# The first groups of an adaLN block: filter poles and first modulation rows on TensorE, statistics of group 0 first

### Which function is being tuned?

```python
mod = (silu(c) @ wmod).reshape(32, 6, 1, 128)          # sa, ca, ga, sb, cb, gb
ga, gb = (sign(g) * maximum(abs(g), 0.25) for g in (ga, gb))
h = layernorm(x) * (1 + ca) + sa                        # x is 32 x 256 x 128
# mixer
z = (rmsnorm(h) * pre_norm_w) @ in_proj_w.T             # 128 -> 384
x2, x1, v = split(causal_conv3(z) + short_b)            # depthwise, 3 taps
filt[d, t] = sum_n residues[d, n] * exp(log_poles[d, n] * t)   # 16 poles, t = 0..255
y = (causal_convolution(x1 * v, filt) + x1 * v * D_skip) * x2
y = y @ out_proj_w.T + h
y = y + (gelu(zm @ l1.T) * (zm @ l2.T)) @ l3.T          # zm = rmsnorm(y) * post_norm_w
x = x + ga * y
# feed-forward: two routed experts and a shared one
h = layernorm(x) * (1 + cb) + sb
out = x + gb * (routed(h) + shared(h))
```

### What was edited?

TensorE adds the poles: GpSimd multiplies the identity by each column of residues (a diagonal block for each pole), and 16 matmuls of such a block with the exponentials of a pole accumulate in bank 4, twelve ahead of phase 1 and four after step 2. The modulation rows of groups 0 and 1 are spread by matmuls whose stationary operand is one column of the identity, broadcast; VectorE reads them from banks 2 and 3. Tiles of x for group 0 are loaded second, and VectorE takes their statistics before the modulation rows. The weights of the projection are scaled after step 0, the other modulation rows (same operations) are made after step 1, and the filter and the gate columns after step 3. The transfers of wmod and of the time row are issued from ScalarE's queue, and two loads of x change places with other transfers. The exponentials lie in the middle Toeplitz tiles instead of the tile of x1 * v.

```diff
@@ -167,12 +167,13 @@
 
         wmod_at = FRONT * toep_w - 6 * P
         filt_at = wmod_at - 2 * length - HW
-        filt_r, time = (toep_front[:, filt_at + i * length:filt_at + (i + 1) * length] for i in range(2))
+        time = toep_front[:, filt_at + length:filt_at + 2 * length]
         filt_p = toep_front[:, wmod_at - HW:wmod_at]
         filt = filt_p[:, P - 1:P - 1 + length]
         assert filt_at >= (FRONT - 1) * toep_w
-        decay = [scratch[:, i * length:(i + 1) * length] for i in range(poles)]
-        mod_at = poles * length
+        decay = [toep_middle[:, i * length:(i + 1) * length] for i in range(poles)]
+        pole_diag = [toep_middle[:, poles * length + i * P:poles * length + (i + 1) * P] for i in range(poles)]
+        mod_at = 0
         mod_sb = scratch[0:batch, mod_at:mod_at + MOD * P]
         bias2 = scratch[0:batch, mod_at + MOD * P:mod_at + (MOD + 3) * P]
         sign = scratch[0:batch, mod_at + (MOD + 3) * P:mod_at + (MOD + 5) * P]
@@ -261,6 +262,10 @@
             for s in range(NG, NG + P1_LAG):
                 step(s, s % 2)
 
+        FIRST_MOD = (bank[2], bank[3])
+        pole_sum = bank[4][:, 0:length]
+        POLES_FIRST = 12
+
         def z_bank(n, odd_step, lag):
 
             return bank[(1, 5)[(odd_step + lag) % 2] + n]
@@ -353,24 +358,24 @@
                 sp.dma_start(dst, src).then_inc(S["rows_in"], 16)
 
             sp.dma_start(cst[:, :], setup[:, 0:setup_w - length]).then_inc(S["setup_in"], 16)
-            sp.dma_start(wmod_sb, wmod).then_inc(S["wmod_in"], 16)
-            sp.dma_start(time, setup[:, setup_w - length:]).then_inc(S["time_in"], 16)
+            sp.dma_start(res3[:, 0:TILES, :], x_tok[:, 0:TILES, :]).then_inc(S["x_first"], 16)
+            sp.dma_start(win_sb, win).then_inc(S["win_in"], 16)
             row_copies(bias2, 0, 3, batch)
             row_copies(taps_row, 3, 6, P)
-            sp.dma_start(win_sb, win).then_inc(S["win_in"], 16)
-            sp.dma_start(res3[:, 0:P1_LAG * TILES, :], x_tok[:, 0:P1_LAG * TILES, :]).then_inc(S["x_in0"], 16)
+            sp.dma_start(res3[:, TILES:P1_LAG * TILES, :], x_tok[:, TILES:P1_LAG * TILES, :]).then_inc(S["x_in0"], 16)
             sp.wait_ge(S["mod01_ready"], 1)
             sp.dma_start(mod_dram.ap()[:, 0:2 * P], mod_sb[:, 0:2 * P]).then_inc(S["mod01_out"], 16)
             sp.wait_ge(S["mod01_out"], 16)
             for s in range(2):
-                sp.dma_start(mod1[s][:, :], mod_rows(0, 2, s)).then_inc(mod1_in[s], 16)
-            sp.wait_ge(S["mod_ready"], 1)
-            sp.dma_start(mod_dram.ap()[:, 2 * P:], mod_sb[:, 2 * P:5 * P]).then_inc(S["mod_out"], 16)
-
+                sp.dma_start(mod1[s][:, :], mod_rows(0, 2, s + 2)).then_inc(mod1_in[s], 16)
             def load_x(first, end, done):
                 tiles_of = slice(first * TILES, end * TILES)
                 sp.dma_start(res3[:, tiles_of, :], x_tok[:, tiles_of, :]).then_inc(S[done], 16)
 
+            load_x(P1_LAG, 2 * P1_LAG, "x_in1")
+            sp.wait_ge(S["mod_ready"], 1)
+            sp.dma_start(mod_dram.ap()[:, 2 * P:], mod_sb[:, 2 * P:5 * P]).then_inc(S["mod_out"], 16)
+
             def load_mod1(s):
                 sp.wait_ge(S["h_s"], s - 1)
                 sp.dma_start(mod1[s % 2][:, :], mod_rows(0, 2, s)).then_inc(mod1_in[s % 2], 16)
@@ -384,10 +389,7 @@
                 dst = y_dram.ap()[ds(cg * CG, CG), :].rearrange("(u q) (b t) -> (q b) u t", q=QUAD, t=length)
                 sp.dma_start(dst, y_stage[cg % STAGES][:, :].rearrange("p (u t) -> p u t", t=length)).then_inc(y_out[cg % STAGES], 16)
 
-            load_x(P1_LAG, 2 * P1_LAG, "x_in1")
-            load_mod1(2)
             load_x(2 * P1_LAG, NG, "x_in2")
-            load_mod1(3)
             sp.dma_start(w_sb[:, :], weights).then_inc(S["w_in"], 16)
             sp.dma_start(l3_sb[:, :], l3w).then_inc(S["w_in"], 16)
             sp.wait_ge(S["filt_d"], 1)
@@ -440,6 +442,8 @@
 
         @block.scalar
         def _(act):
+            act.dma_start(wmod_sb, wmod).then_inc(S["wmod_in"], 16)
+            act.dma_start(time, setup[:, setup_w - length:]).then_inc(S["time_in"], 16)
             act.wait_ge(S["setup_in"], 16)
             act.activation(silu_c[:, :], C("cT"), ACT.Silu).then_inc(S["silu"], 1)
             act.wait_ge(S["time_in"], 16)
@@ -487,7 +491,6 @@
                 if s == P1_LAG - 1:
                     act.wait_ge(S["mod01_out"], 16)
                     act.wait_ge(S["mod_out"], 16)
-                    act.wait_ge(S["filt_d"], 1)
                     act.wait_ge(S["win_scaled"], 2)
 
             act.sem_inc(S["xv_s"], 1)
@@ -581,6 +584,14 @@
 
             dve.tensor_tensor(gate_diff[:, :], C("gate")[:, 1:2], C("gate")[:, 0:1], ALU.subtract).then_inc(S["gate_set"], 1)
 
+            dve.wait_ge(S["x_first"], 16)
+            for j in range(TILES):
+                i = dve.bn_stats(stats[:, 6 * j:6 * j + 6], tok(0, j))
+            i.then_inc(S["bn1"], 1)
+            dve.wait_ge(S["bn1"], 1)
+            for j in range(TILES):
+                i = dve.bn_aggr(mv[:, 2 * j:2 * j + 2], stats[:, 6 * j:6 * j + 6])
+            i.then_inc(S["mvar1"], 1)
             dve.wait_ge(S["mod_mm"], 1)
             m = bank[5][0:batch, :]
             m2 = bank[6][0:batch, 0:2 * P]
@@ -590,46 +601,37 @@
 
             dve.tensor_scalar(row(0), m[:, P:2 * P], 1.0, None, ALU.add)
             dve.tensor_copy(row(1), m[:, 0:P]).then_inc(S["mod01_ready"], 1)
-            dve.wait_ge(S["rows_in"], 32)
-            dve.tensor_scalar(row(3), m2[:, 0:P], 1.0, None, ALU.add)
...
-            dve.tensor_tensor(row(5), row(6), bias2[:, 0:P], ALU.mult).then_inc(S["mod_ready"], 1)
-
-            acc = (filt, filt_r)
-
-            def sum_poles(first, end):
-
-                for n in range(first, end):
-                    dve.wait_ge(S["decay_done"], n + 1)
-                    r = C("residues")[:, n:n + 1]
-                    if n == 0:
-                        dve.wait_ge(S["filt_zero"], 1)
-                    if n < 2:
-                        dve.tensor_scalar(acc[n], decay[n], r, None, ALU.mult).then_inc(S["filt_acc"], 1)
-                    else:
-                        dve.wait_ge(S["filt_acc"], n - 1)
-                        dve.scalar_tensor_tensor(acc[n % 2], decay[n], r, acc[n % 2], ALU.mult, ALU.add).then_inc(S["filt_acc"], 1)
-                if end == poles:
-                    dve.wait_ge(S["filt_acc"], poles)
-                    dve.tensor_tensor(filt, filt, filt_r, ALU.add).then_inc(S["filt_sum"], 1)
-                    dve.wait_ge(S["filt_sum"], 1)
-                    dve.tensor_tensor(filt[:, 0:1], filt[:, 0:1], C("d_skip"), ALU.add).then_inc(S["filt_d"], 1)
+
+            def other_modulations():
+
+                dve.wait_ge(S["rows_in"], 32)
+                dve.tensor_scalar(row(3), m2[:, 0:P], 1.0, None, ALU.add)
...
+                dve.tensor_tensor(row(5), row(6), bias2[:, 0:P], ALU.mult).then_inc(S["mod_ready"], 1)
+
+            def filter_rows():
+
+                dve.wait_ge(S["filt_mm"], 1)
+                dve.wait_ge(S["filt_zero"], 1)
+                dve.tensor_copy(filt, pole_sum).then_inc(S["filt_sum"], 1)
+                dve.wait_ge(S["filt_sum"], 1)
+                dve.tensor_tensor(filt[:, 0:1], filt[:, 0:1], C("d_skip"), ALU.add).then_inc(S["filt_d"], 1)
 
             def scale_win():
 
@@ -642,9 +644,11 @@
                         i = dve.scalar_tensor_tensor(win_taps[:, at:at + P], win_sb[:, at_w:at_w + P], C("pre_w"), taps_row[:, at:at + P],
                                                      ALU.mult, ALU.mult)
                 i.then_inc(S["win_scaled"], 1)
+
+            def gate_columns():
                 dve.wait_ge(S["gT_mm"], 1)
                 for k in range(2):
-                    i = dve.tensor_copy(gT[:, :].rearrange("p (b k) -> p k b", k=2)[:, k, :], bank[4][:, k * batch:(k + 1) * batch])
+                    i = dve.tensor_copy(gT[:, :].rearrange("p (b k) -> p k b", k=2)[:, k, :], bank[4][:, length + k * batch:length + (k + 1) * batch])
                 i.then_inc(S["gT_s"], 1)
 
             high = w_hi[:, :].bitcast(F32)
@@ -702,20 +706,24 @@
                     dve.wait_ge(S["tap1"], s - 2)
                     tap(2).then_inc(S["conv_s"], 1)
                 if has(s, 0, loop):
-                    dve.wait_ge(mod1_in[odd], s * 8 + (8 if odd else 16))
-                    normalise(s, lambda j: tok(s, j), lambda j: tok(s, j), mod1[odd], (0, 2), (1, 2), "cent_s", "rstd1_s").then_inc(S["h_s"], 1)
-
-            EARLY_POLES = 6
+                    if isinstance(s, int) and s < 2:
+                        dve.wait_ge(S["mod_bcast"], s + 1)
+                        rows_now = FIRST_MOD[s]
+                    else:
+                        dve.wait_ge(mod1_in[odd], s * 8 - (8 if odd else 0))
+                        rows_now = mod1[odd]
+                    normalise(s, lambda j: tok(s, j), lambda j: tok(s, j), rows_now, (0, 2), (1, 2), "cent_s", "rstd1_s").then_inc(S["h_s"], 1)
 
```

(88 more changed lines are left out.)

### What does the profiler show before the change?

How to read it: one execution, slowest core, us unless ns; L and a number is a source line. 1 busy time by engine, 2 the same in 40 slices (tenths; PEclk the granted TensorE clock), 3 DMA queues, 4 the chain that set the end, 5 groups by cost and what they waited for, 6 DMA issues and landing times.

```text
span 650.0 us, 11171 instructions
## 1 busy us (share of the span) xinstructions
PE 591.7 (91%) x3062; PEld 423.7 (65%) x3062; DVE 507.9 (78%) x1079; ACT 396.5 (61%) x913; POOL 231.7 (36%) x249
## 2 busy tenths in 40 slices
PE   1499999989255999999999999999999999999997
PEld 0244454447144777777877778777777877778775
DVE  4888888621325898988889898898988889898884
ACT  5378778751231675756656665575756657665565
POOL 1445545410220434414245241434414245241430
PEclk9999999999657999999999999999999999999999
DMA  7866777629612012031110202112031111202001
GB/s 182 251 197 224 233 222 218 231 70 304 227 46 74 0 42 66 24 89 48 41 58 30 67 30 80 48 40 65 24 89 48 41 55 34 67 29 82 16 0 32
DMA packets 57184, 60.54 MB, mean 93 GB/s; under 512 B 2560, under 2 KB 48464, under 8 KB 57040
## 3 DMA queue, kind: packets, MB, share of 16 engines
q1 hardware_dynamic: 52784, 54.05, 27.5%
q10 hardware_dynamic: 4384, 6.29, 2.8%
HBM read 47.47 MB, written 12.86 MB: 93 GB/s over the span
## 4 chain that ended last, share of the span: by engine, by line
PE 81%; DMA 6%; DVE 5%; ACT 3%; issue 3%; POOL 1%; SPq 0%; ACTq 0%; DVEq 0%; POOLq 0%
PE bank L993 32%; PE bank L1011 20%; PE bank L924 11%; PE bank L1063 6%; PE bank L914 6%; DMA convolved<-stage 3%; PE bank L1028 2%; PE bank L947 2%; DVE hid_lo L346 1%; PE bank L971 1%; DMA modulation<-xv 1%; DMA mod<-modulation 1%; DVE hid L732 1%; DMA toep_front<-wmod 1%; DVE res L670 0%
## 5 line engine op out<-in xcount | busy, mean ns | idle before, releaser
L346 DVE TENSOR_TENSOR hid_lo<-hid,hid_hi 128x512 fp32r<-128x512 f32 x176 | 150.3, 861 | 26.0 <-ACT hid_hi L527 23.8
L526 ACT ACTIVATE hid<-bank,w_sb 128x512 f32<-128x512 f32 x112 | 76.9, 686 | 77.4 <-PE bank L993 71.5
L924 PE MATMUL bank<-hT,win_taps 128*128 128x512 f32 (+2 forms) x192 | 88.5, 597 | 0.0
L993 PE MATMUL bank<-h2T_hi,w_hi 128*128 128x512 f32 x208 | 86.1, 414 | 1.6 <-DVE h2T_lo L735 1.5
L993 PE MATMUL bank<-h2T_lo,w_hi 128*128 128x512 f32 x208 | 82.6, 397 | 0.0
L993 PE MATMUL bank<-h2T_hi,w_lo 128*128 128x512 f32 x208 | 82.6, 397 | 0.0
L1011 PE MATMUL bank<-hid_hi,w_down_hi 128*128 128x512 f32 x192 | 80.3, 418 | 0.9 <-DVE hid_lo L346 0.3
L828 POOL TENSOR_SCALAR rstd<-mv 128x4 f32<-128x4 f32 x32 | 7.2, 225 | 202.4 <-DVE mv L684 202.4
L527 ACT ACTIVATE hid_hi<-bank,w_sb 128x512 fp32r<-128x512 f32 x112 | 76.4, 682 | 0.0
L1011 PE MATMUL bank<-hid_lo,w_down_hi 128*128 128x512 f32 x192 | 75.4, 393 | 0.0
L1011 PE MATMUL bank<-hid_hi,w_down_lo 128*128 128x512 f32 x192 | 75.0, 391 | 0.0
(11 more groups left out here) (117 smaller groups left out, 1176.5 us busy)
## 6 DMA issues: line engine op xcount, KB each, us to landing
toep_middle<-filter SPq DMA_DIRECT2D x8, 1024.0 KB, 6.7
toep_front<-filter SPq DMA_DIRECT2D x6, 1024.0 KB, 6.9
mod<-modulation SPq DMA_DIRECT2D x16, 384.0 KB, 3.5
mod<-modulation SPq DMA_DIRECT2D x16, 256.0 KB, 4.2
gate_rows<-stage ACTq DMA_DIRECT2D x16, 256.0 KB, 4.0
convolved<-stage SPq DMA_DIRECT2D x16, 256.0 KB, 5.4
xin<-x SPq DMA_DIRECT2D x16, 256.0 KB, 2.8
x_now<-gate_rows SPq DMA_DIRECT2D x16, 256.0 KB, 3.3
```

What stands on the lines that cost most here:

```text
L346: engine.tensor_tensor(ring(hid_lo, k), ring(hid, k), ring(hid_hi, k).bitcast(F32), ALU.subtract).then_inc(S["lo_pool" if k in LO_POOL els ...
L526: act.activation(ring(hid, k), UB[q % 4][:, :], ACT.Relu, bias=bias)
L924: i = pe.matmul(by_sequence(dst[:, :])[:, :, lag:], win_taps[:, at:at + P], by_sequence(h[:, :])[:, :, 0:length - lag], start=lag == 0, st ...
L993: i = pe.matmul(dst, w[:, column:column + width], x[:, :], start=first, stop=last)
```

### How long did it take before?

| what | value |
|---|---|
| time, median of 3 (lowest to highest) | 651.43 us (650.78 to 652.14) |
| the profiled execution: time, span | 651.84 us, 650.0 us |
| busy over the span: TensorE, VectorE, ScalarE, GpSimd | 591.7, 507.9, 396.5, 231.7 us |
| 8.00 to 16.00 us: TensorE, VectorE busy | 0.42, 6.70 us |
| 16.00 to 24.00 us: TensorE, VectorE busy | 1.09, 6.83 us |
| 24.00 to 32.00 us: TensorE, VectorE busy | 6.46, 7.36 us |
| 32.00 to 39.40 us: TensorE, VectorE busy | 5.99, 6.21 us |

### What happened to the run time?

The kernel needs nearly the same time, 0.32% less.

The changed kernel took 649.47 us (median of 17 executions, 647.36 to 651.24) against 651.24 us before (17 executions, 650.29 to 653.76): ratio 0.9968, 95% interval 0.9957 to 0.9980. On another chip it took 648.95 us (12 executions) against 651.87 us (28): 0.9955, interval 0.9937 to 0.9973. So it is faster, by about 2 to 3 us, and not by the 5 us of the forecast.

A forecast was written before the change was run, and what follows sets the result against it. TensorE, saturated through phase 1 from 39.39 us, was taken as the bound. Group 2 about 8 us earlier, less 2.2 for the filter wait and 0.8 for group 4's rows, gave 5 us: 646.4 us, range 644.2 to 649.2.

The forecast's parts named there:

- TensorE's saturated stretch from step 4 on sets the end: Phase 1: TensorE runs without a gap from 39.39 us, so the change is worth what it moves that start.
- Two broadcast matmuls replace 7.6 us of transfers, and group 0 gains about 6 us: Front, group 0: modulation rows skip the DRAM trip; matmuls take 1.3 to 1.8 us instead, statistics come earlier.
- Group 2 is normalised about 8 us earlier: Front, group 2: sum of group 0's gain, VectorE's saving between groups 1 and 2, and weight scaling moved behind group 0.
- 1.5 us between groups 1 and 2: VectorE, between groups 1 and 2: modulation rows replace ten poles and the end of the filter, saving another 1.5 us.
- Twelve poles at the faster pass rate end near 17 us: TensorE, before the first transposes: added poles take 5 to 10 us, ending about when group 0 is ready.
- The wait for the filter gives 2.2 us back, late rows of group 4 another half to one: End of step 3: TensorE waits for filter and gate columns, 2.2 us; at step 6 late rows cost 0.5 to 1.
- the slow poles: Slower case, near 654 us: twelve poles at the slow rate hold TensorE past 21 us; slower had chance 0.06.

### Why was the prediction wrong?

**Main cause.** The change was forecast to bring 5 us and brought 1.8 us in the medians of the first comparison, 2.9 in those of a second one on another chip. Most of what is missing went to falls of TensorE's clock behind idle time that the change itself makes. The changed kernel leaves TensorE idle in two places in the front, ahead of step 2 and at the end of step 3, and in three of its four profiled executions the granted clock then fell to 1.2 GHz for some microseconds. These four, all of the same program, took 647.18 us with no fall, 648.77 with one, and 650.98 and 651.24 with two. With the second gap filled by two useless matmuls the kernel took 646.88 us against 648.95 for the unaltered one on the same chip; with the filter's copy and the gate columns made one step earlier, which removes that wait, it took 646.48. That the fillers work by preventing the fall is not shown in a trace of its own, as the one profiled execution with them had no gap ahead of step 2, and so no fall there either.

A second part is missing in the front itself: even with no fall phase 2 begins only 3.3 us earlier than before (139.25 against 142.56 us), not 5. In that execution VectorE waited 1.5 us for the inverse root of group 0, which GpSimd makes only behind twelve diagonal blocks. That its time, 647.18 us, still lies 4.5 us under the kernel before on its chip (651.63, one execution) is in part no merit of the forecast: about 1 us of it came behind the start of phase 2, where the forecast saw no change.

**"TensorE's saturated stretch from step 4 on sets the end": right.** In the execution with no fall step 4 moved by 3.65 us, step 6 by 3.26 and phase 2 by 3.31.

**"Two broadcast matmuls replace 7.6 us of transfers, and group 0 gains about 6 us": too much by 2.** It gained 3.9 us. The rows were centred at 10.3 us, but GpSimd spent 6.98 us on twelve diagonal blocks and gave the inverse root at 12.7 us. The forecast put no price on those blocks at all. With only four of them ahead of the inverse root, group 0 was normalised at 11.6 us instead of 13.9.

The Trainium skill, "GPSIMD Engine Reference", section 3.1, puts GpSimd at about 2.6 cycles for an element of an operation on two tensors against about 1 on VectorE. This case has one tensor and a column as inputs and agrees in direction: such a product of 128x128 took 0.58 us on GpSimd (6.98 / 12) and 0.28 us on VectorE, on the projection's weights in the same trace.

**"Group 2 is normalised about 8 us earlier": 6.1 us.** The forecast's own two terms, 6 us for group 0 and 1.5 us between groups 1 and 2, give 7.5; it took 8. With eight of the twelve blocks moved behind the inverse root it was 8.1 us (25.1 against 33.3). The other step of that sum held: from the end of group 1 to the statistics of group 2 VectorE took 3.1 us with the other modulation rows (19.93 to 23.00), 4.5 us with the poles (24.51 to 29.04).

**"Twelve poles at the faster pass rate end near 17 us": 15.2 to 19.8 us, and it mattered the other way round.** They ended at 15.2 and 15.3 us in the two executions with both falls (0.23 us for a pass of 256 columns), and at 19.8 us in the one with no fall (8.12 us for 24 passes). The forecast took the slow poles for the danger and an early end for harmless. The early end was the worse one: TensorE then stood idle for 3.2 us, fell to the lower clock, and took 4.18 us for the first six tap passes instead of 2.73.

**"The wait for the filter gives 2.2 us back, late rows of group 4 another half to one": about right in length.** In the execution with no fall, group 3 is ready 6.0 us earlier and step 4 begins 3.65 us earlier, so 2.35 us went there; by step 6 another 0.4 us was gone, while VectorE waited 0.88 us for the rows of group 4.

**The step that failed in kind** is that TensorE's wait for the filter at the end of step 3 was priced as its length only, 2.2 us, and its idle time ahead of step 2 at nothing. Each is also an idle stretch, and the clock fell behind the wait in three of the four profiled executions, behind the gap ahead of step 2 in both that had one. The fall at the end of step 3 cost 1.7 us more (8.60 us from step 4 to step 5 instead of 6.92), the fall ahead of step 2 put step 4 off by 1.4 to 1.7 us. The Trainium skill, "TensorE: Matmul & The Clock Gate", section "What's actually happening", says that the activity monitor's observation runs freely, so that the same kernel gives different counts of slow matmuls from run to run. The four executions agree: in the same program the 24 pole passes took 5.45 us in the two with both falls, 7.24 us in the one with one and 8.12 us in the one with none.

**Left open.** What decides whether a given gap ends in a fall was not found: at the end of step 3 TensorE waited 1.97 us for the filter with no fall behind it in one execution, and 1.92 us with a fall in two. Nor was the share of falls among executions measured, as only profiled ones show them. Between the start of phase 2 and phase 3 the one trace of the kernel before lost about 1 us more than those of the changed kernel (from the start of phase 2 to the first product of phase 3: 35.4 against 34.2 to 34.6 us); with one trace of before, this may be chance.

### What carries over to other kernels?

When work is moved ahead of or into a pipeline's filling, look for new idle stretches of TensorE, and price each twice: its length, and a slow stretch behind it. A wait that ends a step can be nearly free if the work it waits for is put one step earlier, where its engine has idle time (here VectorE was busy for 1.25 of the 4.00 us from 28 to 32 us). And price the helper: blocks that an otherwise idle engine makes "for free" are not free if the first group's chain runs through that engine.

### What did the runs show of the hardware?

- Two extra matmuls without use (1.88 us of TensorE's time, in the gap at the end of step 3) went with a median lower by 2.1 us, 646.88 against 648.95.
- The granted clock in the record does not show every slow stretch: in the kernel before it is 1.00 from 24 to 28 us, while the weight loads of successive passes of 512 columns began 0.85 us apart (25.42, 26.27, 27.13 us), as they do after a recorded fall to 0.50.
- Time saved ahead of a stretch at low clock was partly lost in it: with the filter copied one step earlier the first product of phase 3 came 1.9 us before that of the kernel with two useless matmuls in the gap (171.86 against 173.74). TensorE's granted clock was 0.50 in both from 184.2 to 187.3 us and back at 1.00 from 188 us. The first matmuls with l3, behind that stretch, began only 0.8 us earlier (190.06 against 190.85), and the whole span was 0.2 us shorter (644.9 against 645.1).
